# ViT tower, gate context of the attention bias: weights stationary, output straight into features x tokens

**Trace summary.** How to read it: one execution, slowest core, us unless ns; L and a number is a source line. 1 busy time by engine, 2 the same in 40 slices (tenths; PEclk the granted TensorE clock), 3 DMA queues, 4 the chain that set the end, 5 groups by cost and what they waited for, 6 DMA issues and landing times.

```text
span 301.0 us, 6983 instructions
## 1 busy us (share of the span) xinstructions
PE 270.5 (90%) x2440; PEld 244.9 (81%) x2440; DVE 227.8 (76%) x653; ACT 130.3 (43%) x396; POOL 89.6 (30%) x132
## 2 busy tenths in 40 slices
PE   0195999989999999999999999999999999979964
PEld 0172989979989989989889899899899899869753
DVE  1947879676787987887887878878879879665463
ACT  1306764475256164274264273273462551732200
POOL 1706300230251541431432333413414514312110
PEclk9998699999999999999999999999999999997999
DMA  6691343402101202202102102102012011011000
GB/s 176 176 317 74 139 160 89 145 2 54 57 0 30 84 14 39 84 6 59 65 5 72 47 12 70 42 19 75 29 26 84 17 29 52 1 39 41 2 17 16
DMA packets 13763, 18.56 MB, mean 62 GB/s; under 512 B 7474, under 2 KB 11368, under 8 KB 13104
## 3 DMA queue, kind: packets, MB, share of 16 engines
q1 hardware_dynamic: 13184, 16.83, 19.0%
q10 hardware_dynamic: 496, 1.22, 1.5%
q0 software_dynamic: 64, 0.26, 0.3%
HBM read 11.89 MB, written 1.28 MB: 44 GB/s over the span
## 4 chain that ended last, share of the span: by engine, by line
PE 74%; DVE 7%; DMA 5%; issue 5%; SPq 4%; ACT 3%; POOL 2%; DVEq 0%; POOLq 0%; ACTq 0%
PE bank L595 19%; PE bank L596 17%; PE bank L597 17%; PE bank L655 5%; PE bank L782 3%; DMA wa<-w_exp 3%; PE bank L758 3%; PE bank L643 2%; DVE xn L832 2%; SPq L306 2%; DMA xt<-x_in 2%; PE bank L706 2%; PE bank L605 1%; DVE hT_lo L917 1%; SPq L319 1%
## 5 line engine op out<-in xcount | busy, mean ns | idle before, releaser
L341 POOL TENSOR_TENSOR rs<-ve,nhalf 114x1 f32<-114x1 f32 x44 | 28.0, 636 | 134.8 <-DVE ve L827 128.8
L595 PE MATMUL bank<-fold_hi,uT_hi 128*114 128x256 f32 x176 | 53.8, 306 | 0.6 <-DVE acc L944 0.5
L596 PE MATMUL bank<-fold_lo,uT_hi 128*114 128x256 f32 x176 | 49.3, 280 | 0.0
L597 PE MATMUL bank<-fold_hi,uT_lo 128*114 128x256 f32 x176 | 49.3, 280 | 0.0
L595 PEld LDWEIGHTS bank<-fold_hi,uT_hi 128*114 128x114 f32 x176 | 31.1, 177 | 1.3 <-DVE acc L944 1.1
L596 PEld LDWEIGHTS bank<-fold_lo,uT_hi 128*114 128x114 f32 x176 | 31.2, 177 | 0.0
L597 PEld LDWEIGHTS bank<-fold_hi,uT_lo 128*114 128x114 f32 x176 | 31.0, 176 | 0.0
L944 DVE SCALAR_TENSOR_TENSOR acc<-bank,hot,acc 114x256 f32<-114x256 f32 x66 | 29.6, 476 | 1.7 <-PE bank L597 1.2
L595 PE MATMUL bank<-k_bd,q_bd 128*114 128x304 f32 x66 | 22.8, 346 | 0.0
L371 POOL TENSOR_TENSOR pr<-sd,rsum 114x304 f32<-114x304 f32 x22 | 14.9, 697 | 24.4 <-DVE rsum L1049 24.4
L643 PE MATMUL bank<-cst,xn 114*128 114x114 f32 x66 | 8.9, 274 | 13.9 <-DVE xn L832 13.9
(11 more groups left out here) (171 smaller groups left out, 816.2 us busy)
## 6 DMA issues: line engine op xcount, KB each, us to landing
xt<-x_in SPq DMA_DIRECT2D x11, 342.0 KB
k_bd<-k_s SPq DMA_DIRECT2D x88, 28.5 KB, 2.0
v_bd<-v_s SPq DMA_DIRECT2D x66, 38.0 KB
wexp<-w_exp SPq DMA_DIRECT2D x2, 1024.0 KB, 8.8
wa<-w_exp SPq DMA_DIRECT2D x2, 1024.0 KB, 7.0
wa<-w_attn SPq DMA_DIRECT2D x1, 1536.0 KB, 9.2
out<-res SPq DMA_DIRECT2D x11, 114.0 KB
wp<-w_patch SPq DMA_DIRECT2D x1, 768.0 KB, 11.0
```

What stands on the lines that cost most here:

```text
L341: pool.tensor_tensor(out_ap, in_ap, nhalf[:], ALU.pow).then_inc(result, 1)
L595: pe.matmul(o, lh, rh, start=(n == 0), stop=False)
L596: pe.matmul(o, lh, rl, start=False, stop=False)
L597: ins = pe.matmul(o, ll, rh, start=False, stop=(n == last))
```

**Starting point.**

- median of 3 runs: 303.1 us (301.66 to 305.96)
- profiled execution, its own time: 302.82 us
- span of the profile: 301.0 us
- mean granted clock of TensorE: 0.983
- PE busy: 270.5 us (90%), 2440 instructions
- PEld (weight loads) busy: 244.9 us (81%)
- DVE busy: 227.8 us (76%)
- ACT busy: 130.3 us (43%)
- POOL busy: 89.6 us (30%)
- chain that ended last: PE 74%, DVE 7%, DMA 5%, issue 5%, SPq 4%, ACT 3%, POOL 2%

**Computes.**

```python
mixed_q = hidden_states @ wq + bq
mixed_k = hidden_states @ wk + bk
mixed_v = hidden_states @ wv + bv
glo = jnp.mean(mixed_q, axis=1, keepdims=True)
c = jnp.tanh(mixed_q @ wfq + bfq + (glo @ wfg + bfg))     # the context part of the gates
c = _split_heads(c)
p = jnp.sum(c * up[None], axis=-1)
z = jnp.sum(c * uz[None], axis=-1)
P = jax.nn.sigmoid(p) * key_len
Z = jax.nn.sigmoid(z) * key_len
G = -(j[None, None, None, :] - P[..., None]) ** 2 * 2.0 / Z[..., None] ** 2
scores = jnp.einsum('bhqd,bhkd->bhqk', q, k) / jnp.sqrt(jnp.float32(D)) + G
probs = jax.nn.softmax(scores, axis=-1)
...
```

**Change tried.** The product for `c` is turned around. The weights are now the stationary operand, in two halves of 128 features (`m`), and the high and low parts of q and of the means move, 114 tokens wide; the result lands in bank 1 as features x tokens, where tanh reads it. The 12 matmuls of 256 moving columns become 24 of 114. The copy `craw` and the two transposes are gone. TensorE's wait for `k`, which reads bank 1, moves from before the transposes to before the product, and on ScalarE tanh comes before the copy `ctx_hi`.

```diff
@@ ACT
                 if a:
                     act.wait_ge(done["mm_c"], i + 1)
-
-                    act.copy(craw[:], bank[0][0:TOK, 0:DIM]).then_inc(done["craw"], 1)
-                if b:
-                    act.wait_ge(done["mm_ctx"], i)
-                    act.copy(flat(ctx_hi[:]), bank[4][:, 0:KC * TOK]).then_inc(done["ctx_hi"], 1)
-                if a:
-                    act.wait_ge(done["mm_cT"], i + 1)
                     for m in range(KC):
                         ins = act.activation(cth[:, m, :], bank[1][:, m * TOK:(m + 1) * TOK], ACT.Tanh, bias=bf[:, m:m + 1])
                     ins.then_inc(done["cth"], 1)
+                if b:
+                    act.wait_ge(done["mm_ctx"], i)
+                    act.copy(flat(ctx_hi[:]), bank[4][:, 0:KC * TOK]).then_inc(done["ctx_hi"], 1)
+                if a:
                     if has_next(i):
 
                         patches_hi(0, i + 1)
@@ PE
                     pe.wait_ge(done["glo_lo"], i + 1)
                     if first:
                         pe.wait_ge(done["wb_lo"], 3)
-                    mm3(bank[0][0:TOK, 0:DIM], [(q_hi[:, j, :], q_lo[:, j, :]) for j in range(KC)] +
-                        [tuple(t[:, j].rearrange("p g t -> p (g t)") for t in (glo_hi, glo_lo)) for j in range(KC)],
-                        [(wa_hi[:, which, j, :], wa_lo[:, which, j, :]) for which in (WFQ, WFG) for j in range(KC)])\
-                        .then_inc(done["mm_c"], 1)
+                    pe.wait_ge(done["k"], i + 1)
+                    for m in range(KC):
+                        part = slice(m * 128, (m + 1) * 128)
+                        ins = mm3(bank[1][:, m * TOK:(m + 1) * TOK],
+                                  [(wa_hi[:, which, j, part], wa_lo[:, which, j, part]) for which in (WFQ, WFG) for j in range(KC)],
+                                  [(q_hi[:, j, :], q_lo[:, j, :]) for j in range(KC)] +
+                                  [tuple(t[:, j].rearrange("p g t -> p (g t)") for t in (glo_hi, glo_lo)) for j in range(KC)])
+                    ins.then_inc(done["mm_c"], 1)
                 if b:
...
                 if a:
-                    pe.wait_ge(done["k"], i + 1)
-                    pe.wait_ge(done["craw"], i + 1)
-                    transpose(bank[1], craw, done["mm_cT"])
                     if has_next(i):
                         transpose_patches(0, i + 1)
```

More of the change, by code:

```diff
@@ L132, in vit_tower @@
         glo_lo = sb("glo_lo", [128, KC, IMGS, SEQ], F32R)
-        craw = sb("craw", [TOK, DIM])
         cth = sb("cth", [128, KC, TOK])
@@ L194, in vit_tower @@
             st3 mv3 ve3 rs3 hn mm_hT hT_hi hT_lo mm_qk qt kt q q_hi q_lo q_bd mm_k k k_hi k_lo k_bd
-            mm_v v_s v_bd gsum glo_hi glo_lo mm_c craw mm_cT cth mm_pz epz epz1 rp sps spn sp_hi sp_lo mm_spT spT
+            mm_v v_s v_bd gsum glo_hi glo_lo mm_c cth mm_pz epz epz1 rp sps spn sp_hi sp_lo mm_spT spT
             mm_g mm_s sq sc smax sd ex ssum rsum pr mm_pT pT mm_ctx ctx_hi ctx_lo mm_o h2
@@ L557, in iteration @@
                     act.wait_ge(done["mm_c"], i + 1)
-                    act.copy(craw[:], bank[0][0:TOK, 0:DIM]).then_inc(done["craw"], 1)
+                    for m in range(KC):
+                        ins = act.activation(cth[:, m, :], bank[1][:, m * TOK:(m + 1) * TOK], ACT.Tanh, bias=bf[:, m:m + 1])
+                    ins.then_inc(done["cth"], 1)
                 if b:
@@ L563, in iteration @@
                 if a:
-                    act.wait_ge(done["mm_cT"], i + 1)
-                    for m in range(KC):
-                        ins = act.activation(cth[:, m, :], bank[1][:, m * TOK:(m + 1) * TOK], ACT.Tanh, bias=bf[:, m:m + 1])
-                    ins.then_inc(done["cth"], 1)
                     if has_next(i):
```

**Outcome.** Run time went up by 3.3%.

The changed kernel takes 312.42 us (median of 10 runs, 311.2 to 314.83) against 304.26 us (10 runs, 300.13 to 306.27) for the kernel before: ratio 1.0332, 95% interval 1.0275 to 1.0388. It is slower, by 8 to 12 us by the ratio; the two medians are 8.2 us apart.

The account below looks back on a forecast made before the run. TensorE was taken to set the time. Per tile, 2.7 us added minus 1.7 us removed gives 1.0 us, 11 us over eleven tiles, so about 314 us, range 308 to 336.

Parts of the forecast that it names:

- That TensorE's stream is paid in full: TensorE sets the time, so whatever the change adds to or takes from its stream is paid or won eleven times.
- The price of the loads: In the new product for c, each matmul's load of 128 stationary columns sets the pace: 0.112 us, 24 taking 2.7 us.
- The terms of the sum: Per tile: 2.7 us added by 24 matmuls, 1.7 us removed with 12 matmuls, two transposes and hand-overs; sum 1.0 us.
- The slow rival: New product's short float32r matmuls take four times as long per column, 0.19 us each: about 335 us; chance a third.
- The fast rival: New product's full 128-column loads are quicker than 114-column ones and hide, near 0.06 us a matmul: about 300 us.

**Why the time came out as predicted.**

**The main cause.** The kernel is slower because 12 matmuls of 256 moving columns became 24 of 114, each with its own load of 128 stationary columns, and those loads follow one another every 0.112 us. That is hardly less than the 0.118 us that the 256-column matmuls had cost, and there are twice as many. The product grew from 1.51 to 2.71 us a tile. With only 64 stationary columns in each of the same 24 matmuls it took 1.49 us and the kernel 299.2 us instead of 312.4; with 38 moving columns in place of 114 it stayed at 2.68 us. With the old product put back and the copy and transposes still gone the kernel took 300.2 us. The two kernels without the copy and the transposes are thus 12.2 us apart through the product alone, more than the whole loss, and the missing transposes gave a little of it back.

**That TensorE's stream is paid in full** held for ten tiles of eleven. The forecast said that whatever is added to it is paid eleven times. The period of the loop grew by 1.01 us (21.46 to 22.47), exactly what the product (+1.20) and the lost transposes (-0.19) add up to in the stream, and the wait for hT_lo, the one that comes in ten iterations, stayed at 2.4 us in total. The first tile did not pay: the second product started at 65.46 us against 65.66 us before, because TensorE had waited 1.19 us for qk ahead of it, once, and no longer does. The forecast counted only the wait for hT_lo. In the two profiled executions the last tile's attention context starts 10.1 us later (292.75 against 282.63 us), which is ten times 1.01. ScalarE lost 2.9 us of busy time, and none of it shows in the period. Nor did the earlier wait for k or the new place of tanh make TensorE wait: no wait for either is among its waits after the change, and the kernel with the old product put back kept both and was 2 to 5 us faster than the kernel before.

**The price of the loads** held. The forecast took 0.10 us for 114 stationary columns from a product that moves only 8 columns, and scaled it to 0.112 us for 128. The matmuls start 0.112 us apart ((139.45 - 136.99) / 22). Halving the stationary columns gave 0.059 us ((132.95 - 131.66) / 22). The Trainium skill, on its page "TensorE: Matmul & The Clock Gate", section "LDWEIGHTS (loading the stationary operand)", has a load take its columns divided by 1.2, in ns: 107 ns for 128 and 53 ns for 64. The traces agree to within 5 and 10%, at 112 and 59 ns: they are some 5 ns longer.

**The terms of the sum** were a little off: both the cost of the product and the saving of the transposes were taken too large. For the product the forecast took 2.7 against 1.42 us, a growth of 1.28 us; it was 1.20 (2.71 against 1.51), as the first of the 24 matmuls is followed after 0.05 us. Either product is 0.09 us longer than its spacing gives, because 0.20 us pass from its last matmul to the next product, and that cancels. For the transposes with their hand-overs it took nearly 0.3 us; they gave back 0.19, because the six transposes that follow took 0.57 us to their successor instead of 0.51. Both errors cancel, which is luck: 1.0 us a tile was forecast and 1.01 came. The forecast of 314 us is eleven tiles, 11 us, on a median of 303.1 us; measured were 312.4 us against 304.3 us, and a ratio worth 8 to 12 us.

**The slow rival**, that short float32r matmuls stream at four times the time per column and the kernel takes about 335 us, was given a third and did not happen. With 64 stationary columns the same matmuls of 114 moving columns start 0.059 us apart, so 114 columns take no longer than that; at the rate of the 256-column matmuls (0.118 us, 0.46 ns a column) they would take 0.053 us. The trace of the changed kernel agrees at one place, where the first of the 24 is followed after 0.05 us. The upper end of the range, 336 us, was there for it and turned out not to be needed.

**The fast rival**, that full loads of 128 columns are quicker than those of 114 and hide, did not happen: per column they cost the same, 0.112 us for 128 and 0.10 us for 114. The Trainium skill bears on this on the same page, section "Weight-path perf modes — Fast Weight Load (FWL) and DoubleRow": the quick load is on for 128 weights where the input type is not FP32. The trace agrees: it lists these weights as f32, and their full load of 128 columns, at 0.112 us, was not quick.

**What stays open.** The profiled spans differ by 12.9 us, of which ten tiles explain 10.1. The other 2.8 us lie behind the start of the last tile's attention context, where the granted clock was at 0.50 in one stretch of four us after TensorE had worked only 1.37 of four. Runs with the same mean granted clock of 0.989 are 9.8 us apart. Whether the change makes such stretches at the end more frequent was not tested.

**What to carry to other kernels.**

In these float32r streams a matmul cost about the greater of its moving columns and its load of stationary columns: 0.112 us with 128 stationary columns whether 114 or 38 moved, 0.059 us with 64 stationary and 114 moving, 0.118 us with 114 stationary and 256 moving. A load of 128 columns is thus worth nearly as much as 256 moving ones. Here it paid to keep the operand with more columns on the moving side, even at the price of a copy and two transposes (0.2 us a tile); other shapes were not tried. Before turning a product around, count its loads, and look in the same trace for a product with very few moving columns: its spacing is the price of one load. And judge such a change by the spacing of starts and the period of the loop, not by the duration of a matmul, which barely differs (0.27 us for 38 columns, 0.27 to 0.28 us for 114, 0.28 us for 256).

**What the runs showed of the hardware beyond that.**

The clock of TensorE fell where the engine never idled. In the changed kernel with only 38 of the 114 tokens moved through the product for `c`, hence 24 matmuls of 38 moving columns in a row, PE busy for 2.80 of 2.80 us, the granted clock was 1.00 during the stretch and 0.50, which is 1.2 GHz, from 147 to 150 us, about one microsecond behind it; in between came the attention context, another 48 matmuls of 38 columns. TensorE was busy for the whole of that time too. It did so once in every iteration (a period of 23.97 us against 22.47), and the kernel took 325.4 us though it moved a third of the columns in that product. With 114 columns in the same matmuls, and just as busy an engine (2.71 of 2.71 us), the granted clock was 1.00 from 37 to 280 us of the span. Why the one lost the clock and the other did not was not tested; for an experiment it means that work taken away can cost time elsewhere, so that the spacing in the trace has to be read beside the time of the run.
